# The silu multiply of a Mamba block moved from VectorE to GpSimd, with an added pass on ScalarE

### Which function is being tuned?

```
def _mamba(x, ...):                       # twice: features 0..255 forward, 256..511 with time flipped
    xh, z = split(x @ in_w.T)             # 512 channels each
    xc = silu(causal_conv4(xh) + conv_b)
    dt, Bm, Cm = split(xc @ xproj_w.T, [32, 48])
    delta = softplus(dt @ dt_w.T + dt_b)
    h_t = h_(t-1) * exp(delta_t * A) + delta_t * B_t * xc_t      # 16 states per channel
    y = sum_s(h * C) + xc * D
    return (y * silu(z)) @ out_w.T

x = layernorm(x + concat(mamba_1, mamba_2))
x = layernorm(x + (silu(x @ w_gate.T) * (x @ w_up.T)) @ w_down.T)    # hidden size 1536
```

### Which lines change?

ScalarE, which wrote tanh(h) into xc, adds a second pass over the same tile: Identity with bias 1.0, after waiting for the first. GpSimd then multiplies xc by xh, one tick after the tick of the tanh. VectorE no longer has its instruction, which did (xc + 1) * xh in one pass. The xproj job moves from tick 17 to 18, and the four dt jobs with their softplus move from ticks 18, 20, 23, 25 to 19, 21, 24, 26. The gate/up jobs stay at ticks 15, 16, 17, 19, 21, 24, 26, 27 and on. The banks are given out anew by the same rule.

```diff
--- before.py
+++ after.py
@@ -46,8 +46,8 @@
 TAP_TICK = (4, 7, 10, 13)
 CONV_TICK = (6, 9, 12, 15)
 XC_TICK = (8, 10, 13, 16)
-P_TICK = 17
-D_TICK = (18, 20, 23, 25)
+P_TICK = 18
+D_TICK = (19, 21, 24, 26)
 Z_TICK = (10, 14, 22, 30)
 O_TICK = (6, 7)
 NORM1_STATS, NORM1_RSTD, NORM1_APPLY = 8, 9, 11
@@ -263,6 +263,7 @@
         s_pairs = sem("tap_pairs_added")
         s_conv = sem("conv_added")
         s_xth = sem("xc_tanh_ready")
+        s_xth1 = sem("xc_tanh_plus_one_ready")
         s_xc = sem("xc_ready")
         s_abs = sem("softplus_abs_ready")
         s_exp = sem("softplus_exp_and_tanh_ready")
@@ -648,6 +649,8 @@
                     if b == 0 and "fin" in parts:
                         filled(act, MiscJob(c, hh, "O1", CH))
                     nc.scalar.activation(xc[:, qn, b, :], xh[:, b % 2, 0:T], ACT.Tanh).then_inc(s_xth, 1)
+                    act.wait_ge(s_xth, n + 1)
+                    nc.scalar.activation(xc[:, qn, b, :], xc[:, qn, b, :], ACT.Identity, bias=1.0).then_inc(s_xth1, 1)
 
                 def dt_b_c_out():
                     j = MiscJob(c, hh, "P", CH)
@@ -822,6 +825,11 @@
                     pool.wait_ge(s_pairs, n + 1)
                     nc.gpsimd.tensor_tensor(xh[:, b % 2, 0:T], tmp4[:, 0, :], tmp4[:, 1, :], ALU.add).then_inc(s_conv, 1)
 
+                def xc_silu(b):
+                    n = 4 * un + b
+                    pool.wait_ge(s_xth1, n + 1)
+                    nc.gpsimd.tensor_tensor(xc[:, qn, b, :], xc[:, qn, b, :], xh[:, b % 2, 0:T], ALU.mult).then_inc(s_xc, 1)
+
                 def delta_and_du(b):
                     n = 4 * un + b
                     freed(pool, MiscJob(c, hh, f"D{b}", CH))
@@ -851,6 +859,8 @@
                         for b in range(4):
                             if CONV_TICK[b] == k:
                                 conv_add(b)
+                            if XC_TICK[b] + 1 == k:
+                                xc_silu(b)
                             if D_TICK[b] + 3 == k:
                                 delta_and_du(b)
                     if "ffn" in parts:
@@ -948,12 +958,6 @@
                     dve.wait_ge(s_gth, 24 * (c - 1) + f24 + 1)
                     nc.vector.scalar_tensor_tensor(hid[:, f24 % FT, :], hid[:, f24 % FT, :], 1.0, misc[:, j.bank, 0:TF],
                                                    ALU.add, ALU.mult).then_inc(s_freed[j.bank], 1)
-
-                def xc_silu(b):
-                    n = 4 * un + b
-                    dve.wait_ge(s_xth, n + 1)
-                    nc.vector.scalar_tensor_tensor(xc[:, qn, b, :], xc[:, qn, b, :], 1.0, xh[:, b % 2, 0:T],
-                                                   ALU.add, ALU.mult).then_inc(s_xc, 1)
 
                 def four_z(b):
                     j = MiscJob(c, hh, f"D{b}", CH)
@@ -999,8 +1003,6 @@
                             norm_stats(0, c - 1)
                     if "front" in parts:
                         for b in range(4):
-                            if XC_TICK[b] == k:
-                                xc_silu(b)
                             if D_TICK[b] + 1 == k:
                                 four_z(b)
                             if D_TICK[b] + 2 == k:
```

### What did one profiled run look like?

The page is one execution under the profiler, slowest core; times in us unless marked ns, Lnnn a source line. Parts: engine busy times, 40 slices in busy tenths (PEclk is TensorE's granted clock), DMA queues, the critical chain, the costliest instruction groups (busy, mean ns, idle before and its releaser), DMA issues.

```text
span 4905.6 us, 59624 instructions
## 1 busy us (share of the span) xinstructions
PE 3812.8 (78%) x14592; PEld 2158.0 (44%) x14592; DVE 4495.9 (92%) x4653; ACT 2861.3 (58%) x6114; POOL 3675.7 (75%) x2188
## 2 busy tenths in 40 slices
PE   2346978878796887979778696987879688697878
PEld 0013535445353544535445353544535354353556
DVE  3999999999999999999999999999999999999961
ACT  3556566666556556656566656656655665655531
POOL 4777877787787778778778777778778777887731
PEclk6668989999898998989889898988989899898999
DMA  4534544554444544445454354454445454354522
GB/s 127 167 121 137 152 127 151 152 151 129 139 143 135 159 145 130 148 128 157 135 163 139 115 153 128 149 152 149 126 135 152 132 162 143 123 154 125 156 84 79
DMA packets 332329, 680.90 MB, mean 139 GB/s; under 512 B 86848, under 2 KB 88128, under 8 KB 331904
## 3 DMA queue, kind: packets, MB, share of 16 engines
q1 hardware_dynamic: 331904, 676.19, 45.5%
HBM read 583.58 MB, written 92.27 MB: 138 GB/s over the span
## 4 chain that ended last, share of the span: by engine, by line
DVE 42%; PE 35%; issue 13%; SPq 3%; ACT 3%; POOL 1%; DMA 1%; DVEq 1%; ACTq 0%; POOLq 0%
PE misc L462 31%; DVE dA L917 21%; DVE states L927 12%; PE y L462 4%; SPq L394 2%; DVE misc L969 1%; DVE stats L884 1%; ACT dA L618 1%; DMA gate_up_w<-gu_scratch 1%; DVE misc L962 1%; DVE zs L943 1%; DVE hid L949 1%; SPq L375 1%; DVE xc L901 1%; ACT tmp L641 1%
## 5 line engine op out<-in xcount | busy, mean ns | idle before, releaser
L809 POOL TENSOR_TENSOR states<-dd_rep,b_rep 128x1024 f32<-128x1024 f32 x1024 | 2414.2, 2376 | 538.8 <-PE y L462 511.5
L917 DVE TENSOR_TENSOR_SCAN dA<-dA,carry,states 128x512 f32<-128x512 f32 x2048 | 2595.6, 1277 | 40.2 <-ACT dA L618 29.8
L618 ACT ACTIVATE dA<-dd_rep,a_neg 128x512 f32<-128x512 f32 x2048 | 1331.2, 683 | 1167.1 <-DVE states L927 1118.4
L462 PE MATMUL misc<-xnT,gate_up_w 128*128 128x256 f32 x6144 | 1535.9, 410 | 142.6 <-DVE dd L972 76.9
L462 PEld LDWEIGHTS misc<-xnT,gate_up_w 128*128 128x128 f32 x6144 | 1248.3, 207 | 557.9 <-issue 195.0
L927 DVE TENSOR_TENSOR states<-dA,c_rep 128x1024 f32<-128x1024 f32 x1024 | 1233.6, 1205 | 0.0
L462 PE MATMUL y<-states,fold 128*32 128x512 f32 x4096 | 607.0, 718 | 715.2 <-DVE states L927 715.0
L462 PE MATMUL misc<-down_w,hid 128*128 128x512 f32 x1536 | 681.2, 595 | 13.1 <-DVE hid L949 12.7
L462 PEld LDWEIGHTS y<-states,fold 128*32 128x32 f32 x4096 | 119.6, 121 | 1077.5 <-issue 738.7
L462 PE MATMUL misc<-x_in,in_w 128*128 128x512 f32 x1024 | 517.4, 633 | 78.9 <-ACT xnT L711 42.1
L836 POOL TENSOR_TENSOR hid<-hid,up_f 128x256 f32<-128x256 f32 x384 | 279.4, 728 | 260.7 <-DVE hid L949 260.7
(11 more groups left out here) (62 smaller groups left out, 2891.8 us busy)
## 6 DMA issues: line engine op xcount, KB each, us to landing
dd_rep<-dd_scratch SPq DMA_DIRECT2D x4096, 64.0 KB, 2.1
gate_up_w<-gu_scratch SPq DMA_DIRECT2D x384, 512.0 KB, 4.1
dd_scratch<-dd SPq DMA_DIRECT2D x128, 512.0 KB, 5.1
b_rep<-bc_scratch SPq DMA_DIRECT2D x256, 128.0 KB, 2.9
c_rep<-bc_scratch SPq DMA_DIRECT2D x256, 128.0 KB, 2.9
x_in<-xT_dram SPq DMA_DIRECT2D x32, 512.0 KB, 5.1
res<-x_dram SPq DMA_DIRECT2D x16, 1024.0 KB, 5.5
out_dram<-xn SPq DMA_DIRECT2D x16, 1024.0 KB, 4.4
```

Source lines behind the costliest of these rows:

```text
L462: return nc.tensor.matmul(out_, lhsT, rhs, start=(k == 0), stop=(k == n - 1), skip_group_check=True)
L618: nc.scalar.activation(dA[:, k % 2, j, :], dd_rep[:, r, 0, :], ACT.Exp, scale=a_neg[:, hh, BLK * b + r, 2 * p + j:2 * p + j + 1]).then_inc ...
L809: nc.gpsimd.tensor_tensor(states[:, k % SLOTS, :, :], dd_rep[:, r, 1, :].unsqueeze(1).broadcast_to([P, 2, T]), b_rep[:, 2 * p:2 * p + 2, : ...
L917: last = nc.vector.tensor_tensor_scan(dA[:, k % 2, j, :], dA[:, k % 2, j, :], states[:, k % SLOTS, j, :], carry[:, hh, BLK * b + r, n1:n1 ...
```

### What were the times without the change?

| | |
|---|---|
| time, median of 3 | 4907.68 us (4904.86 to 4911.08) |
| time of the profiled execution | 4907.35 us, span 4905.6 us |
| VectorE (DVE) busy | 4495.9 us, 92% |
| TensorE (PE) busy | 3812.8 us, 78% |
| GpSimd (POOL) busy | 3675.7 us, 75% |
| ScalarE (ACT) busy | 2861.3 us, 58% |
| chain that ended last | DVE 42%, PE 35%, issue 13%, DMA queue 3%, ACT 3%, others less |
| mean granted TensorE clock | 0.881 of full speed |

### What was predicted before the run?

The prediction took VectorE to bound the kernel (busy 4495.9 of 4905.6 us). The silu's move gains 157 us, the ticks' unevenness takes off 12, net about 145: 4763 us, 8 times in 10 between 4715 and 4835.

### Faster or slower?

Run time went down by 2.9%.

| | before | after |
|---|---|---|
| time, median | 4909.38 us | 4768.15 us (4764.95 to 4772.85) |
| ratio to before | | 0.9714, 95% interval 0.9697 to 0.9731 |
| profiled execution | 4907.35 us | 4769.01 us, span 4767.1 us |

The account below looks back on a forecast made before the run.

Parts of the forecast that it names:

- VectorE is the limit where the silu stood: First half of each unit's front: VectorE busy 9.84 and 10.00 us of ten, TensorE 7.39 and 0.00.
- the whole 188.6 us of the group: VectorE's silu multiplies: 128 instructions of 1474 ns, all expected to come off VectorE.
- more than half of each silu multiply was waiting beside GpSimd: VectorE's silu multiplies read only SBUF: shortest 660 ns, median 1656; over half read as waiting for memory beside GpSimd's multiplies.
- the moved ticks cost 12 us: Dt matmuls move from ticks between gate/up jobs onto such jobs' ticks; 12 us taken off for unevenness.
- the silu's move brings 157 us: Gain from VectorE's lost silu: 5.9 + 3.9 = 9.8 us a chunk, 157 us over 16 chunks.
- 2 us a chunk for a full TensorE in the second half step: TensorE, full around ticks 13 to 16, keeps about a third of VectorE's 5.9 us saving, leaving 3.9.
- room over the span, at 58% busy: ScalarE, 58% busy over the span, was said to have room for 128 Identity passes, some 92 us.
- three scan units of lead: GpSimd works some 13 us ahead of VectorE at the silu; four multiplies take 5.1 us, caught up later.
- The strongest way to the other side: GpSimd loses its lead, xh's reload and scans wait: 2 us or more per silu, 260 us, about 4980; slower 0.06.

### Why the predicted time was right and the sum behind it was wrong

The main cause of the outcome is the pair of the two changes. With only the ticks of xproj and dt moved the kernel took 4839 us instead of 4915, 75 us less. With only the silu moved, on the old ticks, it took 4939 us, 24 us more. With both it took 4768. So the silu's move is worth about 71 us on the new ticks, and on the old ones it costs 24. The reason lies in the order of jobs. On the old ticks the xproj job, which needs the last silu, stood in front of a feed-forward gate/up job, on TensorE and again on ScalarE, and VectorE waited for that job's tanh. Between the scans this wait was 43 us in the kernel before, 172 with only the silu moved, 4 with only the ticks moved and 26 with both.

- **That VectorE is the limit where the silu stood, and is relieved: right.** Its busy time fell by 166 us, from 4495.9 to 4329.8. With a shorter instruction in the silu's place and nothing moved, 102 us less busy time made the kernel 75 us faster. For the busy time the forecast took the whole 188.6 us of the group; consecutive instructions overlap a little in the trace, which may be the rest.
- **That more than half of each silu multiply was waiting beside GpSimd: right.** With an instruction of one SBUF input in its place, each took 665 ns in the median (1656 before), and the kernel 4839 us instead of 4915. The same operation with one input in PSUM took 665 to 680 ns throughout the kernel before.
- **That the moved ticks cost 12 us: wrong, and in the wrong direction.** They gained 75 us. The forecast saw dt jobs land on the ticks of gate/up jobs and called it unevenness. It did not look at the order of the jobs inside a tick. VectorE's wait for the gate's tanh fell from 133.7 to 98.9 us and the one for the down projection from 133.9 to 113.9 us. TensorE's matmuls took 75 us less busy time, at a mean granted clock of 0.893 instead of 0.881. That this is a cause is not shown: with xproj and only the early dt jobs moved their busy time fell by 36 us and the kernel became 10 us slower.
- **That the silu's move brings 157 us: more than twice what it brought.** Measured were -24 us on the old ticks and 71 on the new ones. VectorE was spared 158 us against the kernel with only the ticks moved (4487.9 to 4329.8), and 93 us of it came back as idle time (344.2 to 437.3). The only part taken off was 2 us a chunk for a full TensorE in the second half step, and two other prices were put at nothing. With the 71 us they make 137 of the 157; the two were not left out together.
- **The first missing price is ScalarE.** The forecast said that it has room over the span, at 58% busy. Without the added pass the kernel took 4723.5 us, so the pass costs 45 us. The scans' wait for ScalarE's exponentials had grown from 29.8 to 81.3 us, and without the pass it was 50.9.
- **The second is GpSimd.** The forecast gave it three scan units of lead and let four multiplies of 1.28 us come out of that. Without the multiplies the kernel took 4746.7 us, so they cost 21 us. The lead was real for the scans: VectorE waited for GpSimd's products 5 us in all. But the lead is of the scan's products, not of the silu, which stands behind them in GpSimd's list.
- **The strongest way to the other side was half right.** The forecast named late products of GpSimd, with xh's reload and the scans waiting. On the old ticks GpSimd's late product did make the change slower, but through another wait: in the chunk read, xproj waited 3.64 us for the last silu, held the gate/up job behind it, and VectorE stood still for 6.77 us. With xproj put behind that job on TensorE the kernel took 4872 us instead of 4939. In the other half step VectorE still waited 4.55 us a chunk, because ScalarE's copy of xproj's result stood in front of the tanh. The moved xproj tick puts both behind the gate/up job, and in the changed kernel no such wait between the scans is longer than 0.6 us.

The total of 4763 us came out 5 us from the measured 4768 because a gain of the ticks that was missed (87 us between -12 and +75) and a gain of the move that was set too high (157 against 71) cancel. It is no proof of the sum.

What stays open: why, with the silu still on VectorE, the moved ticks work only as a set. The late dt jobs moved alone gave 20 us; xproj and the early dt jobs moved alone cost 10 us, as VectorE's wait for the exponential of a softplus grew from 14.7 to 37.6 us. These waits fit the sign of each run, but do not add up to the 75 us exactly. The moved ticks also change which of the three PSUM banks each job gets. One other dealing, with no job moved, made the kernel slower, at 4942 us; the exact dealing of the changed kernel was not run without its ticks.

### What carries over to other kernels?

When a change moves work and also moves jobs in the schedule, price the two apart; here the part that looked like a mere consequence brought half of the gain, and the other part alone was a loss. A job that waits for a slower producer should not stand in front of one that others need soon: two jobs swapped in one tick were worth 67 us. The same order has to be looked at on every engine that handles the job's result: there, the swap on TensorE alone left a wait of 4.55 us a chunk behind ScalarE's copy. Room over the span is no room at the tick: an engine at 58% and one at 75% took back 45 and 21 us.

### What did the hardware show?

A VectorE instruction with two SBUF inputs (128x512, float32) took 660 ns at the least and 1656 ns in the median beside a busy GpSimd, and in the two places read it ended 0.55 us after a GpSimd instruction. One with a single SBUF input, in the same place, took 659 to 695 ns. One of the same operation with an input in PSUM took 665 to 680 ns. GpSimd's large product became 15 ns shorter in the mean once VectorE's multiply with two SBUF inputs was gone (2376 to 2361 ns). The multiply takes 1274 ns on GpSimd in the median and 660 ns on an undisturbed VectorE; the Trainium skill, GPSIMD Engine Reference, section Key points, calls VectorE structurally about twice as fast for elementwise work, and these rows agree. In this kernel the move still pays, since VectorE did not get the 660 ns while GpSimd was at work.

TensorE lost time to its clock after short waits: the 32 matmuls of two gate/up jobs took 9.64 us behind a wait of 3.69 us, the first four us of them at a granted clock of 0.50 (1.2 GHz), while jobs of 16 took 3.7 us each in the full stretch, where windows show the granted clock at 1.00 (2.4 GHz).
